# Moving three normalisations and one convolution tap to ScalarE, and rotating the queries in place in PSUM

**Profiler page.** The page is one execution under the profiler, slowest core; times in us unless marked ns, Lnnn a source line. Parts: engine busy times, 40 slices in busy tenths (PEclk is TensorE's granted clock), DMA queues, the critical chain, the costliest instruction groups (busy, mean ns, idle before and its releaser), DMA issues. The chain is left out here.

```text
span 1410.0 us, 16742 instructions
## 1 busy us (share of the span) xinstructions
PE 1100.7 (78%) x5490; PEld 590.7 (42%) x5490; DVE 1092.7 (77%) x1214; ACT 704.0 (50%) x1479; POOL 467.0 (33%) x172
## 2 busy tenths in 40 slices
PE   5658886996887779778786986987882266899997
PEld 3225443543444434345453534544441233444443
DVE  4698888768988877797899679889889689734344
ACT  2367765426666642566665327776611133444443
POOL 0034444302444432044444203444466234311010
PEclk9589987997999989879998997998896578999999
DMA  8034444400844442054443503554540320112020
GB/s 288 1 74 88 100 98 86 109 0 12 183 86 86 91 83 75 10 134 98 97 98 76 165 0 79 128 112 90 102 119 0 133 116 0 32 59 89 0 89 30
DMA packets 35249, 116.93 MB, mean 83 GB/s; under 512 B 6352, under 2 KB 7120, under 8 KB 25952
## 3 DMA queue, kind: packets, MB, share of 16 engines
q0 software_dynamic: 9216, 67.11, 24.0%
q1 hardware_dynamic: 25952, 48.80, 10.1%
HBM read 36.21 MB, written 8.39 MB: 32 GB/s over the span
## 5 line engine op out<-in xcount | busy, mean ns | idle before, releaser
L1294 POOL TENSOR_TENSOR ring<-ring,c_sb 128x2048 f32<-128x2048 f32 x64 | 289.8, 4529 | 448.2 <-DVE ring L1061 398.9
L1061 DVE TENSOR_TENSOR_SCAN ring<-dA,ring 128x2048 f32<-128x2048 f32 x64 | 286.4, 4476 | 34.3 <-ACT dA L829 34.3
L556 PE MATMUL SC<-k_sb,queries 128*128 128x512 f32 (+3 forms) x512 | 200.8, 504 | 14.5 <-ACT queries L795 6.8
L593 PE MATMUL AV<-probsT,v_sb 128*64 128x128 f32 x1280 | 107.5, 300 | 112.0 <-DVE heads_out L1043 110.9
L817 ACT ACTIVATE probs<-SC,nmax 128x128 f32<-128x128 f32 (+3 forms) x256 | 132.2, 525 | 92.1 <-DVE nmax L1030 91.8
L829 ACT ACTIVATE dA<-dt,A 128x511 f32<-128x511 f32 x256 | 170.5, 721 | 5.4 <-DVE dA L1147 5.4
L1053 DVE TENSOR_TENSOR ring<-du,BC 128x2048 f32<-128x2048 f32 x64 | 145.4, 2272 | 15.6 <-DMA y<-ring 15.5
L795 ACT ACTIVATE probsT<-TR 128x512 f32<-128x512 f32 (+1 forms) x192 | 101.8, 530 | 94.9 <-PE TR L571 93.8
L1030 DVE TENSOR_REDUCE nmax<-SC 128x2 f32<-128x256 f32 (+3 forms) x128 | 104.6, 817 | 38.7 <-PE SC L558 38.0
L1496 DVE SCALAR_TENSOR_TENSOR hlo<-hid,hscale,hhi 128x512 f16<-128x512 f32 x64 | 67.9, 1069 | 84.5 <-ACT hhi L1555 84.5
L593 PEld LDWEIGHTS AV<-probsT,v_sb 128*64 128x64 f32 x1280 | 75.7, 146 | 136.4 <-issue 99.8
(11 more groups left out here) (189 smaller groups left out, 1846.0 us busy)
## 6 DMA issues: line engine op xcount, KB each, us to landing
y<-ring POOLq DMA_DIRECT2D x64, 1024.0 KB, 7.2
xn<-in_x SPq DMA_DIRECT2D x5, 1024.0 KB, 5.1
zn<-x_scratch SPq DMA_DIRECT2D x5, 1024.0 KB, 7.4
xs<-in_x SPq DMA_DIRECT2D x4, 1024.0 KB, 10.8
queries<-rot SPq DMA_DIRECT2D x64, 64.0 KB, 5.0
x_scratch<-xs SPq DMA_DIRECT2D x4, 1024.0 KB, 5.0
chunk<-in_w_blocks SPq DMA_DIRECT2D x4, 1024.0 KB, 9.9
xres<-x_scratch SPq DMA_DIRECT2D x4, 1024.0 KB, 6.8
```

Source lines behind the costliest of these rows:

```text
L556: mm(o[:, e, 0:keys], q_sb[:, g % 2, 2 * a + e, qt * P:(qt + 1) * P], k_sb[:, g, 0:keys], start=True, stop=False)
L593: last = mm(AV[VD * e:VD * (e + 1), 0:P], v_sb[:, kt, VD * g:VD * (g + 1)], probsT[:, n % 2, e * (qt + 1) + kt, :], start=kt == 0, stop=kt ...
L1061: V.tensor_tensor_scan(r, dA[s % 2][:, :, :].rearrange("p m l -> p (m l)"), r, 0.0, ALU.mult, ALU.add)\
L1294: G.tensor_tensor(ring[s % 2][:, :, :], ring[s % 2][:, :, :], c_sb[:, s % 2, :].unsqueeze(1).broadcast_to([P, NI, S]), ALU.mult).then_inc( ...
```

**Starting point.**

| what | value |
|---|---|
| median of 3 runs | 1410.65 us (1409.53 to 1415.71) |
| the profiled execution | 1411.76 us, its span 1410.0 us |
| TensorE (PE) busy | 1100.7 us, 78% |
| VectorE (DVE) busy | 1092.7 us, 77% |
| ScalarE (ACT) busy | 704.0 us, 50% |
| GpSimd (POOL) busy | 467.0 us, 33% |

**Computes.**

```python
def ln(x):                       # over the last axis, no weights
    return (x - x.mean(-1)) / sqrt(x.var(-1) + EPS)

xn   = ln(x)                     # in front of the compressed projections
cq, ckv, kr = split(xn @ w_in)   # cq and ckv are normalised once more
q_rope = rotate(ln(cq) * gamma_q @ w_uq_rope)     # a*cos + swapped(a)*sin
conv = sum(w[:, k] * padded[:, k:k + S] for k in range(TAPS)) + b   # depthwise, 4 taps
u    = conv * sigmoid(conv)
x1   = x + attention @ w_o
zb   = ln(x1);  gate = zb * sigmoid(zb)           # multiplies the scan's output
```

**Patch.** The means are stored negated. GpSimd makes a second small tile, `shift` = -mean * rstd. ScalarE does the three normalisations as rstd * x + shift and the last tap of the convolution as w * x + b; VectorE keeps the other three taps. The rotation's first product is written over its own operand in PSUM, so that the sum reads one operand from PSUM. The slot in PSUM is given back after the sum and not after the products. The MLP's normalisation adds the negated mean. No other order is changed, except that `gate`'s normalisation now sits in ScalarE's queue directly ahead of tanh, and that the moments of two normalisations wait until ScalarE has read the former statistics.

```diff
 moments:
-    V.tensor_scalar(mean[:, :], total, 0.5, None, ALU.mult)
+    V.tensor_scalar(mean[:, :], total, -0.5, None, ALU.mult)
 rotate (VectorE):
-                    V.tensor_tensor(rot1[:, :], o[:, 0, :], cosq[:, :], ALU.mult)
-                    V.tensor_tensor(rot2[:, :], o[:, 1, :], sinq[:, :], ALU.mult).then_inc(qr_read.sem, 1)
-                    dve.wait_ge(*qr_read(i, g + 1))
-                    V.tensor_tensor(rotq[:, :], rot1[:, :], rot2[:, :], ALU.add).then_inc(qr_ready.sem, 1)
+                    V.tensor_tensor(o[:, 0, :], o[:, 0, :], cosq[:, :], ALU.mult)
+                    V.tensor_tensor(rot2[:, :], o[:, 1, :], sinq[:, :], ALU.mult).then_inc(qr_turned.sem, 1)
+                    dve.wait_ge(*qr_turned(i, g + 1))
+                    V.tensor_tensor(rotq[:, :], o[:, 0, :], rot2[:, :], ALU.add).then_inc(qr_ready.sem, 1)
 normalise (VectorE before, ScalarE now):
-                        last = V.tensor_scalar(o[:, t, :], src[:, t, :], mean[:, t:t + 1], rstd[:, t:t + 1], ALU.subtract, ALU.mult)
+                        last = nc.scalar.activation(o[:, t, :], src[:, t, :], ACT.Identity, scale=rstd[:, t:t + 1], bias=shift[:, t:t + 1])
 gate (ScalarE):
+                    act.wait_ge(*z_rstd(i - 1, 2))
+                    act.wait_ge(*x1_ready.before(i, len(WO_TILES)))
+                    normalise(zb, xs).then_inc(z_ready.sem, 1)
                     act.wait_ge(*z_ready(i - 1, 1))
                     nc.scalar.activation(th2, zb, ACT.Tanh, scale=0.5).then_inc(zt_ready.sem, 1)
 next_batch (ScalarE):
+                    if n == UNITS + 3:
+                        act.wait_ge(*inp_evac(b, 2))
+                        if in_turn(i):
+                            act.wait_ge(*av_done(i, UNITS))
+                        else:
+                            act.wait_ge(w_half, 1)
+                        for m in range(NI):
+                            last = nc.scalar.activation(conv[:, m, :], padded[:, m, TAPS - 1:TAPS - 1 + S], ACT.Identity,
+                                                        scale=hcw[:, m, TAPS - 1:TAPS], bias=hcb[:, m:m + 1])
+                        last.then_inc(conv_tap.sem, 1)
...
+                    if n == UNITS + 6:
+                        act.wait_ge(*cn_rstd(b, 2))
+                        for t in range(NT):
+                            for c in range(2):
+                                k, o = 2 * t + c, comp[:, t, c * CQ:(c + 1) * CQ]
+                                last = nc.scalar.activation(o, o, ACT.Identity, scale=rstd[:, k:k + 1], bias=shift[:, k:k + 1])
+                        last.then_inc(comp_ready.sem, 1)
 turn (ScalarE):
+                            if n == NORM_AT + 4:
+                                stream_norm(i + 1)
 convolution (VectorE):
-                    for k in range(TAPS):
+                    dve.wait_ge(*conv_tap(b, 1))
+                    for k in range(TAPS - 1):
 compressed_norm (VectorE):
+                    dve.wait_ge(*xn_ready(b, 1))
-                    dve.wait_ge(*cn_rstd(b, 1))
-                    for t in range(NT):
-                        for c in range(2):
-                            k, o = 2 * t + c, comp[:, t, c * CQ:(c + 1) * CQ]
-                            last = V.tensor_scalar(o, o, mean[:, k:k + 1], rstd[:, k:k + 1], ALU.subtract, ALU.mult)
-                    last.then_inc(comp_ready.sem, 1)
 turn (VectorE):
+                                dve.wait_ge(*comp_ready(i, 1))
                                 row_moments(i - 1, z_stats, z_var, z_eps)
                             step_widths(i)
-                            if not first:
-                                gate_norm(i)
 power (GpSimd):
                     G.tensor_tensor(rstd[:, 0:width], veps[:, 0:width], mhalf[:, 0:width], ALU.pow).then_inc(done.sem, 1)
+                    pool.wait_ge(*done(i, 1))
+                    G.tensor_tensor(shift[:, 0:width], mean[:, 0:width], rstd[:, 0:width], ALU.mult).then_inc(done.sem, 1)
```

More of the change, by code:

```diff
@@ L235, in decoder_kernel @@
             st = sb("st", [P, 2 * NT, 6])
+            rT_shift = sb("rT_shift", [P, 2 * P + 2 * NT])
             mean, mtmp = sb("mean", [P, 2 * NT]), sb("mtmp", [P, 3, 2 * NT])
             veps, rstd = sb("veps", [P, 2 * NT]), sb("rstd", [P, 2 * NT])
+            shift = rT_shift[:, 2 * P:2 * P + 2 * NT]
             q_sb = queries[:, :].rearrange("p (b h s) -> p b h s", b=2, h=KV)
@@ L251, in decoder_kernel @@
             nmax, rsum, rinv = sb("nmax", [P, 2, 2]), sb("rsum", [P, 2, 2]), sb("rinv", [P, 2, 2])
-            rT = sb("rT", [P, 2, P])
+            rT = rT_shift[:, 0:2 * P].rearrange("p (k q) -> p k q", k=2)
             dt = sb("dt", [P, NI, S])
@@ L296, in decoder_kernel @@
             x_eps, z_eps = signal("x_eps", 1), signal("z_eps", 1)
-            x_rstd, z_rstd = signal("x_rstd", 1), signal("z_rstd", 1)
+            x_rstd, z_rstd = signal("x_rstd", 2), signal("z_rstd", 2)
             xn_ready = signal("xn_ready", 1)
@@ L301, in decoder_kernel @@
             cn_eps = signal("cn_eps", 1)
-            cn_rstd = signal("cn_rstd", 1)
+            cn_rstd = signal("cn_rstd", 2)
             inp_done = signal("inp_done", 2)
@@ L305, in decoder_kernel @@
             pads_zero = sem("pads_zero")
-            conv_step = signal("conv_step", TAPS)
+            conv_tap = signal("conv_tap", 1)
+            conv_step = signal("conv_step", TAPS - 1)
             tanh_ready = signal("tanh_ready", 1)
@@ L336, in decoder_kernel @@
             qr_done = signal("qr_done", KV)
-            qr_read = signal("qr_read", KV, credit=True)
-            qr_ready = signal("qr_ready", KV)
+            qr_turned = signal("qr_turned", KV)
+            qr_ready = signal("qr_ready", KV, credit=True)
             qr_moved = signal("qr_moved", 16 * KV * KV, credit=True)
@@ L377, in q_uses @@
             def q_uses(g):
-                return [("rope", g, (qr_read, g + 1, 0)), ("nope", 2 * g, (qn_evac, 2 * g + 1, 0)),
+                return [("rope", g, (qr_ready, g + 1, 0)), ("nope", 2 * g, (qn_evac, 2 * g + 1, 0)),
                         ("nope", 2 * g + 1, (qn_evac, 2 * g + 2, 0))]
@@ L512, in _ @@
                 quant_load(sp, 0, w_blocks[:, 0:CH])
-                sp.wait_ge(*conv_step(B - 1, TAPS))
+                sp.wait_ge(*conv_step(B - 1, TAPS - 1))
                 quant_load(sp, 1, w_blocks[:, CH:2 * CH])
@@ L853, in c_copy, with normalise, stream_norm @@
                     copy(c_sb[:, s % 2, :], BC[:, :]).then_inc(c_copied.sem, 1)
+                def normalise(o, src):
+                    for t in range(NT):
+                        last = nc.scalar.activation(o[:, t, :], src[:, t, :], ACT.Identity, scale=rstd[:, t:t + 1], bias=shift[:, t:t + 1])
+                    return last
+                def stream_norm(b):
+                    act.wait_ge(*x_rstd(b, 2))
+                    normalise(xn, xn).then_inc(xn_ready.sem, 1)
                 def gate(i):
+                    act.wait_ge(*z_rstd(i - 1, 2))
+                    act.wait_ge(*x1_ready.before(i, len(WO_TILES)))
+                    normalise(zb, xs).then_inc(z_ready.sem, 1)
                     act.wait_ge(*z_ready(i - 1, 1))
@@ L873, in next_batch @@
                     if n == UNITS + 5:
-                        act.wait_ge(*conv_step(b, TAPS))
+                        act.wait_ge(*conv_step(b, TAPS - 1))
                         if in_turn(i):
@@ L943, in turn @@
                         if not last_turn:
+                            if n == NORM_AT + 4:
+                                stream_norm(i + 1)
                             next_batch(i, n, i + 1)
+                stream_norm(0)
                 for n in range(UNITS, LAST + 1):
@@ L965, in row_moments @@
                             lambda n: var(b, n)).then_inc(eps.sem, 1)
-                def normalise(o, src):
-                    for t in range(NT):
-                        last = V.tensor_scalar(o[:, t, :], src[:, t, :], mean[:, t:t + 1], rstd[:, t:t + 1], ALU.subtract, ALU.mult)
-                    return last
                 def stream_stats(b):
@@ L976, in stream_stats @@
                     row_moments(b, x_stats, x_var, x_eps)
-                def stream_norm(b):
-                    dve.wait_ge(*x_rstd(b, 1))
-                    normalise(xn, xn).then_inc(xn_ready.sem, 1)
                 def add_attention(i, k, last_turn):
@@ L992, in add_attention @@
                         V.bn_stats(st[:, t, :], xs[:, t, :]).then_inc(z_stats.sem, 1)
[L995 to L998, removed]
                 def gate(i):
@@ L1070, in _ @@
                 V.tensor_scalar(A[:, :, :], A[:, :, :], -1.0, None, ALU.mult)
-                for sig in (bc_read, qr_read, out_ready, x1_ready, yt_read, gated):
+                for sig in (bc_read, qr_ready, out_ready, x1_ready, yt_read, gated):
                     sig.open(dve)
@@ L1077, in convolution @@
                 def convolution(i, b):
-                    dve.wait_ge(*inp_evac(b, 2))
```

(28 more changed lines are left out.)

**After the run.** The kernel now needs 2.3% less time.

The changed kernel takes 1379.43 us (median, 1376.60 to 1384.64) beside 1411.93 us for the kernel before in the same rounds. The ratio is 0.977, with a 95% interval of 0.975 to 0.979: faster by 32.5 us. The forecast was 1390 us, range 1374 to 1403.

What follows compares the result with a forecast made beforehand. The prediction took VectorE to set the pace where the change acts, in the attention windows. Its terms summed as 1410.65 - 25 - 3 + 7 = 1389.6, say 1390 us, range 1374 to 1403.

Steps and rivals of the forecast that it cites:

- The mechanism: VectorE instructions with all operands in SBUF wait for a running GpSimd product; the rotation's product from PSUM keeps its 0.68 us.
- the share that comes back: Of 41 us taken off VectorE in the attention stages, 60%, 25 us, shorten the time; TensorE and ScalarE waits take the rest.
- rotation standstill: Query rotation's sum in attention: with an operand in PSUM always 0.69 us, so 33.9 - 11.0 = 22.9 us go.
- x normalisation: Normalisation of x leaves VectorE: about 20.1 - 1.9 = 18 us in three turns.
- The gate's term: Ahead of the gate's tanh, four more ScalarE activations add 2.4 us, GpSimd's second operation about 1: 7 us in three turns.
- The first tap's term: Convolution's first tap, 5.78 us on VectorE, moves to ScalarE after its query copies: about 1 us saved per turn, 3 us.
- The normalisation of the compressed projections: Compressed normalisation moved to ScalarE lies beside a busy TensorE: no effect on the time.
- The strongest case for slower: ScalarE's normalisations delay decays and exponentials, the gate's 2.4 us multiply through scans, TensorE swallows 41 us: 1419 us; slower 0.06.

**Why the prediction was right, and which terms were mis-sized.**

**The main cause.** The kernel got faster because VectorE no longer stands still beside GpSimd's running product, above all in the sum of the query rotation. With both operands in SBUF this sum took 0.69 us where GpSimd was idle and up to 4.01 us where it was not, 33.9 us for 16. With one operand in PSUM it took 11.1 us. Put into the old kernel by itself, this edit gave 1385.2 us beside 1413.0, a ratio of 0.9812: 26.6 us (23 to 30), where the whole change gave 32.5. With GpSimd's product cut to a quarter of its columns and VectorE's code left as it was, the sum took at most 0.77 us. In the old kernel and with the short product alike, a stalled sum ended 0.55 us after the product. The second part of the gain is the normalisation of x, which took 6.07 us on VectorE beside such a product: put back there, it made the changed kernel 14 to 16 us slower. The Trainium skill's page "SBUF — State Buffer", section "Who interferes with whom", states that a VectorE instruction with two SBUF inputs contends with a GpSimd instruction that reads SBUF, that the ports they share are an exclusive lock, and that the order of issue decides which of the two blocks. The traces agree: the sum that came second waited, and ended those 0.55 us after the product. The same section says that `tensor_scalar` can contend too; the normalisation of x (6.07 us beside a product, 1.92 without one) agrees.

**The mechanism was read rightly, the share that comes back was not.** The prediction took 22.9 us of rotation standstill and 18 us of x normalisation off VectorE and let 60% of these 41 us, 25 us, appear in the time, because TensorE and ScalarE would hand back the rest. This is the step that failed. The rotation gave 26.6 us for 22.9, and with the normalisation of x put back on VectorE the time rose by 14.4 (by the ratios) to 16.0 us (by the medians) for 18.2 us of VectorE's time: together 41 to 43 us for 41. Plain extra work of 45.7 us (the rotation's second product made five times), which never stands still, lengthened the kernel by 34.3, 75%. This is no even share either. In turns 2 to 4 about 2.9 us each were hidden behind the first rotation sum, because there VectorE already waited 2.8 us for the gate's tanh on ScalarE; the other 37.1 us appeared about in full (37.5 between the two profiled executions). The way to think of it is by stretch: where the others wait for VectorE its time is paid in full, and where another engine comes last it is not paid at all. Busy shares of 85% do not tell the two apart.

**Why a standstill gives back more than its length.** A single one of 3.3 us delayed the next scan by 4.25 us. During it TensorE idled 5.48 us and not 2.17; after that its granted clock read 0.50, the 1.2 GHz level, in a 5 us window where it read 1.00 without the standstill, and the next 16 matmuls took 1.97 us and not 1.09. The Trainium skill's page "TensorE: Matmul & The Clock Gate", section "What's actually happening", states that an idle array falls to 1.2 GHz. By that the surplus would be the clock's, and the rows agree; no run tested it apart.

**The gate's term was right.** The prediction said that four more ScalarE activations ahead of the gate's tanh would cost 7 us in three turns, since ScalarE and not VectorE is late there. With this normalisation back on VectorE the kernel took 1372.6 us, 6.8 less than the changed kernel's 1379.4. Inside it two sizes were off and cancelled. The four activations took 2.92 us, not 2.4, and when they left, the stretch from the first rotation sum to the second got shorter by 2.8 to 3.0 us in each of three turns, back to its length before the change. The last gate, where VectorE's own normalisation had taken 6.09 us with its standstill, got 1.7 us back. GpSimd's second operation takes 0.2 us in the three turns, not 1 (2.27 us at the last gate). The 0.6 us that the prediction put for one activation is that of a plain copy. The Trainium skill's page "ScalarE: Activation LUTs", section "What ACT_TABLE_LOAD costs", states that each scale or bias that is read from a column of SBUF adds about 93 ns; the rows say 0.60 us for a copy from PSUM and 0.80 us for these, which have two, so the trace agrees.

**The first tap's term was too large: it was nothing.** The prediction compared when VectorE and ScalarE would finish the tap, and forecast 3 us. With the tap back on VectorE the kernel took 1376.7 us, within the spread of the changed kernel or a little better. VectorE's standstill of 3.9 us had turned into a wait of 5.35 us for ScalarE, which first has to finish its copies of the transposed input. The step that failed is that neither engine sets the pace there. TensorE is busy for 26.2 of the 27.3 us behind the second input copy and takes up the convolution's result 3.4 us after it is ready. From that copy to the step widths' product it took 56.4, 58.7 and 56.4 us in the three turns before the change and 56.4, 58.8 and 56.4 after it, and the same with GpSimd's short product, where the tap on VectorE was 3.25 us shorter.

**The normalisation of the compressed projections** was put at nothing on ScalarE, since it lies beside a busy TensorE. It lies in the same stretch, whose length did not change, so the traces agree. No run took it alone.

**The sum.** The terms were -25, -3 and +7, in all -21, for a measured -32.5. With measured terms it is about -27 for the rotation, -14 to -16 for the normalisation of x, +7 to +8 for the gate and nothing for the tap, in all -33 to -36, which agrees with the measured -32.5 within the scatter of the runs. The time fell inside the range, 11 us under the forecast. The share alone would have put it about 16 us lower than forecast, and the tap's 3 us that did not come took some of that back.

**The strongest case for slower** was that ScalarE's new work would hold up decays and exponentials while TensorE's pace swallowed the gain. ScalarE did get 47.7 us more to do (704.0 to 751.7), but the exponentials' wait for VectorE's row maxima fell from 91.8 to 58.9 us, so it had the room. One wait of VectorE grew: ahead of `feed` (the scan's input product) it waited 15.5 us for transfers out of the ring into `y` before the change, and 31.5 us after it.

**What to carry to other kernels.**

When an elementwise VectorE row has a mean far above its minimum, look at what GpSimd does at its start: if the row ends a fixed time behind a GpSimd product, put one operand in PSUM (here in place, at no cost) before moving any work to another engine. Moving work paid here only where the old engine set the pace and the receiving one had time: the normalisation of x, moved to an idle ScalarE, gave 14 to 16 us, the same edit at the gate, where ScalarE comes last, cost 7, and at the tap, where TensorE sets the pace, it gave nothing. So before pricing a microsecond, measure the stretch around it between two fixed landmarks and ask which engine's work ends it. Price the time in full where this engine is the last, and at nothing where another is; a standstill during which TensorE's clock falls can cost more than its length (here 4.25 us for 3.31).

**What the runs showed of the hardware that was not expected.**

- A blocked rotation sum ended 0.55 us after GpSimd's product in all eight places of the kernel before, where the product took 4.5 us, and in the three with a product of 1.26 us.
- The feed product, with one operand in SBUF and one in PSUM, took 2.26 to 2.29 us in all 64 places of the kernel before, though 42 of them ran beside GpSimd's product.
- Of the four instructions of a blocked `tensor_scalar` group only one carries the standstill (0.52 to 0.55 us for the others, 4.4 to 4.7 us for this one), so a mean over the group hides it.
- With a VectorE standstill of 3.3 us TensorE was idle for 5.48 us, and its granted clock then read 0.50; without it TensorE was idle for 2.17 us and the clock read 1.00.
- The stretch from the second input copy to the step widths' product kept its 56.4 us while one VectorE row in it took 5.78 us, 2.53 us or was gone.
